# A two-layer attention kernel whose twelve steady passes are written out in place of a loop

## The edit

`bodies()` takes no engine any more. The twelve passes of the loop are made by Python's own `for`, one `Body` after the other, with batch numbers that are integers. The steps of a pass and their order are those of before, on each engine. The counter, its increment and the branch are gone, and so is the register arithmetic for semaphore values and for the addresses of the transfers; every wait is for a constant, and `held` returns its integer.

```diff
-        def bodies(eng):
+        def bodies():
             body = None
             for n in range(4):
                 body = Body(dict(zip("xabcm", range(n, -1, -1))), body)
                 yield body
-            with eng.Fori(0, BATCH - 4) as it:
-                late = Body({"x": it + 3, "a": it + 2, "b": it + 1, "c": it})
-                loop = Body({"x": it + 4, "a": it + 3, "b": it + 2, "c": it + 1, "m": it}, late, body.end)
-                assert len(loop.pairs) % P_RING == 0 and len(loop.banks) % 2 == 0
-                yield loop
-            late = Body({"x": BATCH - 1, "a": BATCH - 2, "b": BATCH - 3, "c": BATCH - 4})
-            yield Body({s: BATCH - n for s, n in LAST.items()}, late, body.end)
+            for n in range(4, BATCH):
+                body = Body(dict(zip("xabcm", range(n, -1, -1))), body)
+                yield body
+            yield Body({s: BATCH - n for s, n in LAST.items()}, body)
...
-            for body in bodies(pe):
+            for body in bodies():
```

More of the change, by code:

```diff
@@ L550, in _ @@
             sp.dma_start(wl2[:, :, :], wide(L1 + "lin2_w")).then_inc(w_in["mlp"], 16)
-            for body in bodies(sp):
+            for body in bodies():
                 for step in body.steps:
@@ L828, in evac_weighed @@
                                          scale=own[:, 0:1]).then_inc(ctx_out[s], 1)
-            for body in bodies(act):
+            for body in bodies():
                 for step in body.steps:
@@ L1001, in evac_weighed @@
                                                ALU.mult, ALU.add).then_inc(ctx_out[s], 1)
-            for body in bodies(dve):
+            for body in bodies():
                 for step in body.steps:
@@ L1065, in normalize @@
                                             .to_broadcast([P, TT, TOK]), ALU.mult).then_inc(normed[s], 1)
-            for body in bodies(pool):
+            for body in bodies():
                 for step in body.steps:
```

## The program it belongs to

```python
def attention(q, k, v, mask):                  # 16 heads
    p = softmax(where(mask, lowest, q @ k.T / sqrt(hd)))
    return p @ v
x = layernorm(x + attention(x Wq, ctx Wk, ctx Wv, mask0) Wo)   # "A", layer 0, then ln0
x = layernorm(x + attention(x q, x k, x v, mask1) o)           # "B", layer 1 self, then ln1
x = layernorm(x + attention(x cq, ctx ck, ctx cv, None) co)    # "C", layer 1 cross, then ln2
x = layernorm(x + relu(x lin1) lin2)                           # perceptron, then ln3
```

## The kernel as it stood

| | us |
|---|---|
| median of 3 runs | 2006.66 |
| lowest, highest | 2006.16, 2006.9 |
| profiled execution | 2005.85 |
| its span | 2004.1 |
| mean granted TensorE clock | 0.984 of full |
| first transposes `ps_t` ahead of round 1 to those ahead of the final pass | 269.64 to 1729.14 |

### Profiler output for the unedited kernel

How to read it: one execution, slowest core, us unless ns; L and a number is a source line. 1 busy time by engine, 2 the same in 40 slices (tenths; PEclk the granted TensorE clock), 3 DMA queues, 4 the chain that set the end, 5 groups by cost and what they waited for, 6 DMA issues and landing times.

```text
span 2004.1 us, 42839 instructions
## 1 busy us (share of the span) xinstructions
PE 1876.5 (94%) x12608; PEld 1443.8 (72%) x12608; DVE 1327.3 (66%) x5194; ACT 1194.2 (60%) x3985; POOL 984.2 (49%) x1014
## 2 busy tenths in 40 slices
PE   8899999999999999999999998999999999998887
PEld 6677777677777777777677776777777777776566
DVE  3565776666667676665766767666676766757773
ACT  3373756566565665656656566665656656555762
POOL 2252646445464554645536464454645535454743
PEclk9999999999999999999999999999999999999999
DMA  8344252261622507134161522616225181444520
GB/s 214 71 74 74 55 84 39 56 101 34 101 40 57 83 34 123 34 66 58 47 110 34 80 43 56 101 34 105 36 64 75 34 123 34 66 68 74 80 43 11
DMA packets 147557, 135.94 MB, mean 68 GB/s; under 512 B 23424, under 2 KB 142976, under 8 KB 147328
## 3 DMA queue, kind: packets, MB, share of 16 engines
q1 hardware_dynamic: 144208, 132.97, 37.4%
q10 hardware_dynamic: 3120, 0.01, 0.1%
HBM read 90.99 MB, written 41.94 MB: 66 GB/s over the span
## 4 chain that ended last, share of the span: by engine, by line
PE 64%; issue 18%; POOL 9%; DVE 5%; ACT 2%; DMA 0%; POOLq 0%; DVEq 0%; ACTq 0%
PE ps_gd L574 27%; PE ps_t L711 10%; PE ps_ga L574 9%; PE ps_s L694 9%; POOL prob L1064 7%; PE ps_av L736 5%; PE ps_av L745 4%; DVE prob L973 2%; PE ps_ga L580 1%; DVE res_ln L931 1%; POOL res_ln L1052 1%; ACT k_ctx L788 1%; DVE stats_ln L934 1%; DVE res_ln L949 1%; ACT prob L801 0%
## 5 line engine op out<-in xcount | busy, mean ns | idle before, releaser
L1064 POOL TENSOR_TENSOR prob<-prob,recip 128x512 f32<-128x512 f32 x768 | 789.2, 1048 | 881.1 <-DVE recip L984 879.9
L801 ACT ACTIVATE prob<-prob,ext 128x256 f32<-128x256 f32 x1536 | 758.1, 501 | 15.8 <-DVE ext L973 15.8
L808 ACT ACTIVATE prob_t<-ps_t 128x512 f32<-128x512 f32 x384 | 229.0, 596 | 460.7 <-PE ps_t L711 460.2
L711 PE MATMUL ps_t<-ident,prob 128*128 128x128 f32 x3072 | 413.3, 276 | 30.1 <-POOL prob L1064 18.3
L711 PEld LDWEIGHTS ps_t<-ident,prob 128*128 128x128 f32 x3072 | 357.2, 142 | 82.0 <-POOL prob L1064 24.7
L989 DVE COPY prob_t<-ps_t 128x512 f32<-128x512 f32 x384 | 262.3, 683 | 174.5 <-PE ps_t L711 170.2
L801 ACT ACTIVATION_READ_ACCUMULATOR prob<-prob,ext 128x1 f32 x1536 | 297.7, 194 | 0.0
L973 DVE CUSTOM_DVE_ANT_0 prob<-ps_s,mask_a 128x256 f32<-128x256 f32 x512 | 186.7, 421 | 116.0 <-PE ps_s L694 113.0
L973 DVE CUSTOM_DVE_ANT_0 prob<-ps_s,mask_b 128x256 f32<-128x256 f32 x512 | 187.4, 419 | 62.2 <-PE ps_s L694 62.0
L973 DVE CUSTOM_DVE_ANT_0 prob<-ps_s,zero 128x256 f32<-128x256 f32 x512 | 185.6, 418 | 24.7 <-PE ps_s L694 24.4
L694 PE MATMUL ps_s<-k_ctx,q 64*128 64x256 f32 x1024 | 149.5, 411 | 11.0 <-ACT k_ctx L788 5.4
(11 more groups left out here) (87 smaller groups left out, 2551.3 us busy)
## 6 DMA issues: line engine op xcount, KB each, us to landing
k_B<-k_parts_B SPq DMA_DIRECT2D x128, 128.0 KB, 5.1
q_B<-q_parts_B SPq DMA_DIRECT2D x128, 128.0 KB, 9.4
k_C<-k_parts_C SPq DMA_DIRECT2D x120, 128.0 KB, 4.5
q_C<-q_parts_C SPq DMA_DIRECT2D x120, 128.0 KB, 4.9
k_parts_C<-k_hl SPq DMA_DIRECT2D x16, 512.0 KB, 3.0
k_parts_B<-k_hl SPq DMA_DIRECT2D x16, 512.0 KB, 3.0
q_parts_B<-q_hl SPq DMA_DIRECT2D x32, 256.0 KB, 2.4
q_parts_C<-q_hl SPq DMA_DIRECT2D x32, 256.0 KB, 11.5
```

Source lines behind the costliest of these rows:

```text
L711: last = nc.tensor.transpose(two(ps_t[e])[:, kt, qt * P:(qt + 1) * P], src[:, e, qt, kt * P:(kt + 1) * P], ident[:, :])
L801: last = nc.scalar.activation(tile, tile, ACT.Exp, bias=ext[:, slot, e, t:t + 1], scale=-1.0, accum_out=sums[:, slot, e, t:t + 1])
L808: nc.scalar.activation(prob_t[:, body.slot(step, PT_RING), 0], two(ps_t[0]), ACT.Copy).then_inc(pt_act[s], 1)
L1064: nc.gpsimd.tensor_tensor(rows, rows, recip[:, slot, e].unsqueeze(2) .to_broadcast([P, TT, TOK]), ALU.mult).then_inc(normed[s], 1)
```

## Expected

TensorE, busy 94% of the span, was taken to bound the kernel. Terms of 7.2 + 2.6 + 6.5 + 0.7 = 17.0 us took 2005.85 to 1988.9 us; with 0.81 us to the median, forecast 1989.7 us, range 1981 to 1999.

## Timing with the edit

The kernel needs nearly the same time, 0.48% less.

The written-out kernel takes 1997.61 us in the median of 19 runs (1980.38 to 2003.12), the kernel before 2004.62 us in 19 runs beside it (1996.4 to 2011.48). The medians lie 7.0 us apart. The ratio of the runs, which goes by their means (1994.42 and 2003.97 us), is 0.9952 with an interval of 0.9931 to 0.9974: faster by some 9.6 us, between 5.2 and 13.8. That is inside the range, on the side that was forecast, and about half the 17.0 us of the sum. The median lies near the 1996.2 us of the first rival, in which the clock falls at the edges as often as before. The execution that was profiled took 1989.85 us, span 1988.0, and so lies next to the forecast of 1989.7; the median of its own runs doesn't, and the difference between the two is the subject of most of what follows.

What follows compares the result with a forecast made beforehand.

Steps and rivals of the forecast that it cites:

- the sum: Whole kernel: gains of 7.2 + 2.6 + 6.5 + 0.7 = 17.0 us, profiled execution becoming 1988.9 us.
- the first rival: At the edges between passes, the clock falls as often as now: only 10.5 us come, 1996.2 us; chance 0.15.
- The branches on TensorE: Eleven branch edges: full-clock edges shorten from 6.69 to 6.04 us, ScalarE's copy then being late next; 7.2 us gained.
- The late VectorE: TensorE's second scores after branch edges: their waits for VectorE, stalled at its own branch, all go; 2.6 us gained.
- The clock at the edges: Eleven edges between passes: one or two clock falls remain in place of six; 2.2 us stay, 6.5 us return.
- The clock late in the rounds: Late gaps waiting on VectorE: untouched by the change, three clock falls costing 5.1 us stay; no gain, no loss.
- the prediction's own sign: Between 270 and 1712 us: more than some seven falls of the granted clock would show the sum wrong.
- the third rival: Equal passes make the clock fall at most of 24 gaps: slower, 2020.6 us if all fall; chance 0.04.
- Register arithmetic: Register arithmetic and register waits in the rounds: mostly hidden by TensorE's queued work; 0.7 us gained.
- Straight-line code: Code supply in the written-out passes: no new issue stalls, 0 us; 23.4 us lost if every pass paid one.
- The second rival: In the rounds, no clock fall at all, at edges or late: 24.5 us gained, 1982.2 us; chance 0.10.

Runs made afterwards that it cites:

- VectorE alone: Only VectorE's twelve passes written out, the other engines keeping the loop, against the kernel before: 2000.65 us, ratio 0.9977.
- the usual one: One more profiled execution of the written-out kernel, no edit, at granted clock 0.984: 1997.37 us, span 1995.5 us.
- filling both gaps: Written-out kernel with projection q moved ahead of ks at the edge and projection vc issued one pair earlier: 1957.6 us, 0.9767 against the kernel before.
- the kernel with the edge filled: Written-out kernel with projection q moved ahead of ks, into TensorE's 1.70 us wait at the edge: 1976.7 us, 0.9861 against the kernel before.
- The hint: Kernel before, loop kept, branch target announced to each engine: at the round's top 2021.44 us; behind 80% of its steps, in a hand-written loop, 2014.8 us.

## Looking back

### Why the prediction was right or wrong

The sign and the range held. The size of the forecast, 17.0 us, was too large, above all by the two terms of the clock. The three runs shown before spanned 0.7 us, while nineteen of the same kernel span 15, so one execution weighed less than I took it to. By its own steps:

- **The branches on TensorE, 7.2 us: right.** (The mean stall is 21.9 / 11 = 1.99 us, where the prediction writes 1.95.) Edges at the full clock take 6.04 us, no "issue" wait is left, and the copy of ScalarE is late next, with the 1.70 us of the earlier trace rows. But the term isn't TensorE's own: with VectorE still branching it turns into 31.3 us of waiting at the second scores. The prediction took both stalls away at once and so didn't need to see that they cover each other.
- **The late VectorE, 2.6 us: right.** The second scores are never late in the written-out kernel, and VectorE alone gave 3.9 us with an interval that holds 2.6.
- **The clock at the edges, 6.5 us returned: mis-sized.** I took one or two falls in eleven edges, 2.2 us. The three profiled executions of the written-out kernel have three, three and four in the rounds, where the loop had six; they cost 3.9 us in the first and 5.6 in the usual one, so 3 to 5 us returned. The step reasoned from "zero of two", the entry and the exit; two gaps without a fall say little of the next eleven, and the same row of late falls, three of twelve at the same length of gap, should have counted for more.
- **The clock late in the rounds, unchanged: this step failed, and by the most.** 5.1 us were to stay; four falls in the first profiled execution, six in the usual one, at 1.7 to 2.4 us each, are 8.2 and 11.6 us. With the edges that is seven and ten falls in place of nine, and in the usual execution the twelve rounds pay 17.2 us to the clock where they paid 13.8. By the prediction's own sign, more than some seven falls, its sum doesn't hold for that execution. Its reason, that the change doesn't touch those gaps, isn't so either: they went from 1.71 to 1.81 us. Whether those 0.1 us bring the additional falls isn't shown. The rounds became equal as the third rival has it, and falls do then follow each other; but only in chains of a few, never in all rounds.
- **Register arithmetic, 0.7 us: smaller.** `c_t,wk` to `w_co` takes 660.02 - 637.06 = 22.96 us as expected, and the round without its edge 113.58 where it took 113.60. That makes about 0.2 us. It was hidden less by queued work, as the prediction has it, than by the wait for VectorE late in the round.
- **Straight-line code, 0: right.** Clean rounds take 119.63 us throughout. TensorE's instruction queue moves 1.74 MB in place of 2.16, and none of TensorE's matmuls in the rounds stands by "issue".
- **Around the rounds:** the sum had nothing ahead of them, and 4.6 us in the first profiled execution and 2.1 in the usual one came from there, with two and one fewer falls of the clock.

For the usual execution the account is 7.2 + 2.6 + 0.2 - 3.4 (the clock in the rounds) + 2.1 (ahead of them) - 0.2 (final pass) = 8.5 us; its span is 2004.1 - 1995.5 = 8.6 us shorter. That is near the number of the first rival, in which 10.5 us come, but only part of its mechanism: at the edges the clock falls three or four times in eleven and not six, and it is the late falls that make up the difference. I had given it 0.15, and the row that pointed that way, gap against gap, was a better guide than the two edges I set against it. The second rival, no fall at all, is what filling both gaps brings, and the third, falls in every round, is seen for seven rounds in the kernel with the edge filled.

The compare-and-branch of 108 ns from the Trainium skill ("Advanced Engine Details and Errata", Control Flow Timing) was set aside for the rows. The runs bear that out: by it the eleven branches would be worth an estimated 1.2 us, and writing out TensorE and VectorE gave 8.5.

What stays open: what decides which gaps of a length bring the clock down. In the written-out kernel both gaps did so in some rounds and not in others, at 1.70 or 1.71 us at the edge and about 1.81 late, the same within 0.02 us from round to round, and with the same work around them. So the length alone doesn't decide it. When a gap comes is the candidate that the even spacing of the seven falls with the edge filled suggests; no run moved that alone.

### What to carry to other kernels

Where every engine runs its own loop, read the "issue" wait behind the branch on each engine, and cost the stalls together: the one on the bounding engine can hide a longer one elsewhere, and taking only the first away made this kernel 1.9% slower. A stall that is removed is worth only what the next wait leaves of it; look for the next wait and fill it, since here the branches gave 0.5% and the two gaps another 2%. And where a term of the sum is the clock, count falls over several executions, and compare kernels at the same mean clock.

### What the runs showed of the hardware

- Behind a taken branch to a target a whole round back TensorE stood still for 1.8 to 2.3 us, and VectorE for 5.2 to 7.1 us in the mean of eleven. With two rounds to a loop TensorE did so at three of six branches (3.6 us once), and ScalarE for 4.0 us, once. The hint removes TensorE's stall and leaves VectorE's.
- TensorE's clock fell behind some idle times of 1.70 us, and of 1.81 us in two pieces, between matmuls and not behind others, at a cost of 1.2 to 1.6 us at an edge and 1.7 to 2.4 late in the round. Broken into waits of 0.26, 0.60 and 0.47 us, the late gap brought no fall in twelve rounds.
- The spread between executions of the written-out kernel follows the granted clock: 1.9 us for each 0.001 of its mean, over 19 runs. It went from 23 us to 1.4, over five runs, once both gaps were filled.
